# A two-layer Mamba, attention and mixture-of-experts kernel: layer 1's expert tiles from one list per expert instead of two, with its tables, stores and finishing rearranged and the scan's first turn and drain reordered

**Profiler page.** The page is one execution under the profiler, slowest core; times in us unless marked ns, Lnnn a source line. Parts: engine busy times, 40 slices in busy tenths (PEclk is TensorE's granted clock), DMA queues, the critical chain, the costliest instruction groups (busy, mean ns, idle before and its releaser), DMA issues.

```text
span 1379.6 us, 30210 instructions
## 1 busy us (share of the span) xinstructions
PE 1307.0 (95%) x10668; PEld 1040.2 (75%) x10684; DVE 889.9 (65%) x3032; ACT 570.2 (41%) x1208; POOL 661.4 (48%) x801
## 2 busy tenths in 40 slices
PE   7999999999999999999998889999999989999996
PEld 5888889888888888767776656666666556899985
DVE  4667534555555555499999678787878763433366
ACT  2222122222222222466767455565655544444441
POOL 2456423333333333455556134445454556777772
PEclk9999999999999999999999899999999999999998
DMA  9941941111111114611111000000000002233377
GB/s 341 222 58 32 91 103 47 47 47 47 48 50 47 51 47 161 196 47 46 46 45 31 16 17 9 18 17 10 17 10 17 10 10 51 96 102 102 113 245 250
DMA packets 77445, 102.04 MB, mean 74 GB/s; under 512 B 13021, under 2 KB 65260, under 8 KB 77312
## 3 DMA queue, kind: packets, MB, share of 16 engines
q1 hardware_dynamic: 59200, 62.35, 17.7%
q0 software_dynamic: 18112, 37.93, 8.6%
HBM read 64.26 MB, written 35.98 MB: 73 GB/s over the span
## 4 chain that ended last, share of the span: by engine, by line
PE 83%; DVE 11%; issue 3%; POOL 2%; ACT 1%; DMA 1%; SPq 0%; DVEq 0%; ACTq 0%; POOLq 0%
PE score L1907 48%; PE mixed L1907 18%; PE side L1907 10%; DVE score L1751 4%; PE side L2156 2%; PE side L1917 1%; PE mixed L2367 1%; DVE ARENA L1759 1%; DVE WGU L1751 1%; DVE X L1864 1%; DMA sh_gu<-in_sh_gu 1%; PE side L2082 0%; DVE ARENA L1770 0%; DVE stats L1214 0%; POOL y_rows L852 0%
## 5 line engine op out<-in xcount | busy, mean ns | idle before, releaser
L1751 DVE CUSTOM_DVE_ANT_0 score<-score,future_b 128x128 f32<-128x128 f32 (+1 forms) x512 | 167.5, 389 | 63.2 <-PE score L1907 62.8
L844 POOL DMA_INDIRECT XN<-xn_rows,slot_tok x84 | 86.6, 1031 | 212.6 <-PE side L2156 192.5
L852 POOL DMA_INDIRECT y_rows<-sh_gu,slot_row x144 | 144.7, 1005 | 76.2 <-ACT sh_gu L1086 39.8
L883 POOL TENSOR_SCALAR_AFFINE_SELECT ARENA<-ARENA 128x256 f32<-128x256 f32 x256 | 97.9, 406 | 155.1 <-ACT ARENA L1128 154.5
L1907 PE MATMUL score<-xT,HT 128*128 128x128 f32 x912 | 167.2, 275 | 0.0
L1128 ACT ACTIVATE ARENA<-score 128x768 f32<-128x768 f32 x128 | 103.9, 811 | 134.2 <-PE score L1907 134.0
L1907 PE MATMUL score<-ARENA 32*128 32x256 f32 (+1 forms) x2048 | 126.9, 354 | 23.8 <-DVE WGU L1751 12.8
L782 POOL DMA_INDIRECT lists<-token_no,w_in x128 | 125.2, 978 | 33.8 <-issue 30.3
L1086 ACT ACTIVATE sh_gu<-mixed 128x256 f32<-128x256 f32 x144 | 55.2, 383 | 205.0 <-PE mixed L1907 205.0
L817 POOL TENSOR_TENSOR WGU<-tri_le,DT 128x1024 bf16<-128x1024 bf16 x48 | 102.4, 2148 | 71.7 <-PE mixed L1907 59.3
L1907 PEld LDWEIGHTS score<-xT,HT 128*128 128x128 f32 x912 | 133.9, 192 | 0.0
(11 more groups left out here) (307 smaller groups left out, 2860.0 us busy)
## 6 DMA issues: line engine op xcount, KB each, us to landing
WGU<-in_gu SPq DMA_DIRECT2D x8, 1024.0 KB, 15.0
WGU<-y_rows SPq DMA_DIRECT2D x32, 256.0 KB, 2.9
ARENA<-y_rows SPq DMA_DIRECT2D x32, 256.0 KB, 4.0
xn_rows<-XN SPq DMA_DIRECT2D x24, 256.0 KB, 2.9
X<-in_u SPq DMA_DIRECT2D x16, 256.0 KB, 6.8
ARENA<-in_dn SPq DMA_DIRECT2D x8, 512.0 KB
x_parked<-X SPq DMA_DIRECT2D x4, 1024.0 KB
X<-x_parked SPq DMA_DIRECT2D x4, 1024.0 KB
```

The costliest lines, as they stand in the source:

```text
L844: x["got"][j % ring].mark(eng.indirect_dma_start(XG[l][j % ring], None, xn_rows[l], bass.IndirectOffsetOnAxis(slot_tok[:, col:col + 1], 0)))
L852: x["out"][j % YRING[l]].mark(eng.indirect_dma_start(y_rows[g], bass.IndirectOffsetOnAxis(slot_row[:, col:col + 1], 0), yo(l, j), None))
L883: ins = eng.affine_select(out=m, in_=m, compare_op=ALU.is_ge, fill=0.0, base=0, pattern=[[0, 2], [1, P]], channel_multiplier=-1)
L1751: ins = eng.tensor_tensor_reduce(s, s, future, -1.0, BIG, ALU.add, ALU.min, NM[:, c, j, at:at + 1])
```

**Timings so far.**

- time, median of 3 runs: 1375.13 us (1374.94 to 1377.04)
- the profiled execution's own time: 1381.35 us
- its span, which all rows are from: 1379.6 us
- TensorE busy: 1307.0 us (95%)
- VectorE, ScalarE, GpSimd busy: 889.9, 570.2, 661.4 us (65%, 41%, 48%)
- chain that ended last, by engine: PE 83%, DVE 11%, issue 3%, POOL 2%, ACT 1%, DMA 1%
- layer 0's scan, layer 1's tiles: about 568 to 775 us, about 1154 to 1357 us of the span

**Reference program.**

```python
xn = _layernorm(x)
x = x + mamba(xn) + moe0(xn)
xn = _layernorm(x)
x = x + causal_attention(xn) + moe1(xn)

def moe1(xf):                      # E = 8, K = 2, I = 128, shared width 256
    scores = softmax(xf @ gate_w.T)
    topk_w, topk_i = top_k(scores, 2);  topk_w = topk_w / topk_w.sum()
    eo = (silu(xf @ wg[e]) * (xf @ wu[e])) @ wd[e]       # for each expert e
    y  = sum of topk_w[e] * eo over the two chosen experts
    return y + (silu(xf @ sg) * (xf @ su)) @ sd
```

**Modification.**

- Layer 1 has one list per expert over all 16 sequences. At least 40 tiles (`FULL`, rounded down to a multiple of 8) are full from the first 12 sequences alone, and their part of the table is made first; the rest, in up to two segments per expert, is made when the last sequence has been placed. There are at most 71 tiles.
- The tables of the first part are made in four pieces spread over two turns of attention (`full_counts`, `full_starts`, `table_row`, `table_tiles`); those of the second part by new functions (`rest_starts`, `rest_rows`, `rest_tiles`) with more operations.
- The stores follow the gathers by 14 tiles at first and by 9 at the end. The shared experts come in turns 2, 7, 13, ..., 70. Ten sequences are finished in turns 61 to 74, and the remaining finishes and gate products behind the last tile are interleaved. SyncE asks for the rows of eight sequences as soon as tiles 0 to 54 are stored, where it asked for two and then for one more after each output.
- In the scan's first turn sequence 0's state and its outputs go ahead of the next convolution and projection; in its drain one `combine` moves from before the gate of sequence 14 to behind it.

```diff
 SPLIT = 12
-NH = (SPLIT * SEQ * TOPK + E * (P - 1)) // P
-NL = ((NSEQ - SPLIT) * SEQ * TOPK + E * (P - 1)) // P
 AHEAD = 8
-PAD = -NH % AHEAD
-assert PAD == -NL % AHEAD
-N1 = NH + NL
+FULL = -(-(SPLIT * SEQ * TOPK - E * (P - 1)) // P) // AHEAD * AHEAD
+SPAN = (SPLIT * SEQ * TOPK + E * (P - 1)) // P
+N1 = (NTOK * TOPK + E * (P - 1)) // P
+TILE_COLS = N1 + -N1 % AHEAD
 WHOLE_COLS = WHOLE + -WHOLE % AHEAD
 BLOCK_COLS = QUARTERS * MIXED + -QUARTERS * MIXED % AHEAD
-UPS = {6 * n - 4: n for n in range(1, 14)}
-FINALS = {NH + 8 + 2 * n: n for n in range(8)}
+UPS = {2 + 17 * (n - 1) // 3: n for n in range(1, 14)}
+FINALS = {SPAN + 6 + 3 * n // 2: n for n in range(10)}
 EARLY = len(UPS) + 1
 BEHIND = 7, 14
 CATCH_UP = 50
+CLOSEST = 9
...
     PARTS = [Part(0, 0, 0, NT, WHOLE, 0, 0, bank[6], 0),
-             Part(1, 1, 0, SPLIT * CH, NH, 0, 0, bank[4], LIST_AT),
-             Part(2, 1, SPLIT * CH, NT - SPLIT * CH, NL, NH, NH + PAD, bank[3], 0)]
+             Part(1, 1, 0, SPLIT * CH, FULL, 0, 0, bank[4], LIST_AT),
+             Part(2, 1, SPLIT * CH, NT - SPLIT * CH, N1 - FULL, FULL, FULL, bank[3], 0)]
...
@@ -710,24 +716,22 @@
             if r.n >= len(FY):
                 FY[u % len(FY)].wait(eng, r.n // len(FY) * TOPK - 1)
             for k in range(TOPK):
-                FY[u % len(FY)].mark(eng.dma_start(YF[u][k], y_of(2 if r.n >= SPLIT else 1, r.n, k)))
+                FY[u % len(FY)].mark(eng.dma_start(YF[u][k], y_of(1, r.n, k)))
         def store_out(r):
             FC.wait(eng, r.n)
             FO[r.u].mark(eng.dma_start(x_out[:, bass.ds(r.n * CH, CH), :], X[:, bass.ds(r.n * CH, CH), :]))
-        inside = len(FINALS)
-        stored_tiles(1, NH - 1)
-        for n in range(2):
+        stored_tiles(1, SPAN - 1)
+        for n in range(YDEEP):
             load_y1(of(n))
-        for n in range(inside):
+        for n in range(YDEEP):
             store_out(of(n))
-            load_y1(of(n + 2))
-        for n in range(inside + 2, SPLIT):
-            load_y1(of(n))
+            if n + YDEEP < SPLIT:
+                load_y1(of(n + YDEEP))
         stored_tiles(1, N1 - 1)
         for n in range(SPLIT, NSEQ):
             load_y1(of(n))
-        for n in range(inside, NSEQ):
+        for n in range(YDEEP, NSEQ):
             store_out(of(n))
...
                 for u in range(2):
                     N[1]["stored"][u].wait(eng, NSEQ // 2 - 1)
-            if j == NH:
+            if j == FULL:
                 eng.wait_ge(s_slots, 3)
             if j < N1:
                 gather_tile(1, j)
-            if j == 7:
+            if j == AHEAD1 - 1:
                 fetch_lists(2)
-            lag = max(BEHIND[1] - max(j - CATCH_UP, 0), BEHIND[0])
+            lag = max(BEHIND[1] - max(j - CATCH_UP, 0), CLOSEST)
             for n in range(stored, j - lag + 1):
                 store_tile(1, n)
                 stored = n + 1
...
         def mamba(new, conv, r, old):
             if r:
-                if not starts(r):
+                if not is_start(r):
                     decays(r)
                 turned_b(r)
+            if r and is_start(r):
+                z_silu(r)
+                state_copy(r)
             if conv:
                 conv_silu(conv)
-            if new and not starts(new):
+            if new and not is_start(new):
                 conv_first(new)
-            if r:
+            if r and is_start(r):
+                table_of(ACT.Exp)
+            elif r:
                 z_silu(r)
                 if isinstance(r.n, int) and r.n == NSEQ - 1:
                     norm_copies(of(0))
...
+        def second_share():
+            tt(rs[:, 4, :], rs[:, 1, :], rs[:, 0, :], ALU.subtract).then_inc(s_m21, 1)
+        def full_counts():
+            RT[1]["rkc"].wait(eng, SPLIT // 2 - 1)
+            link(tt(ex[:, 0, :], run_e, list_e, ALU.subtract))
+            ts(ex_i[:, 0, :], ex[:, 0, :], 0.0, None, ALU.add)
+            link(ts(ex_i[:, 1, :], ex[:, 0, :], float(P - 1), None, ALU.add))
+            ts(ex_i[:, 0, :], ex_i[:, 0, :], 7, None, ALU.arith_shift_right)
+            link(ts(ex_i[:, 1, :], ex_i[:, 1, :], 7, None, ALU.arith_shift_right))
+            link(eng.tensor_copy(ex[:, 6:8, :], ex_i[:, :, :]))
+        def full_starts():
+            link(tt(txe[:, 0, :, :], upto_e, ex[:, 6, :].unsqueeze(1).broadcast_to([P, E, E]), ALU.mult))
+            link(eng.tensor_reduce(ex[:, 2, :], txe[:, 0, :, :], AX.X, ALU.add))
+            link(tt(ex[:, 5, :], ex[:, 2, :], ex[:, 6, :], ALU.subtract))
+            link(stt(ex[:, 3, :], ex[:, 2, :], float(FULL), ex[:, 5, :], ALU.min, ALU.subtract))
+            link(ts(ex[:, 3, :], ex[:, 3, :], 0.0, None, ALU.max))
+        def rest_starts():
             link(ts(ex_i[:, 0, :], ex[:, 0, :], float(P - 1), None, ALU.add))
             link(ts(ex_i[:, 0, :], ex_i[:, 0, :], 7, None, ALU.arith_shift_right))
             link(eng.tensor_copy(ex[:, 1, :], ex_i[:, 0, :]))
-            link(tt(txe[:, 0, :, :], upto_e, ex[:, 1, :].unsqueeze(1).broadcast_to([P, E, E]), ALU.mult))
-            link(eng.tensor_reduce(ex[:, 2, :], txe[:, 0, :, :], AX.X, ALU.add))
+            eng.tensor_copy(seg_first[:, 0, :], ex[:, 3, :])
+            eng.tensor_copy(seg_first[:, 1, :], ex[:, 7, :])
+            tt(seg_len[:, 0, :], ex[:, 7, :], ex[:, 3, :], ALU.subtract)
+            link(tt(seg_len[:, 1, :], ex[:, 1, :], ex[:, 7, :], ALU.subtract))
+            link(tt(txe, upto_e.unsqueeze(1).broadcast_to([P, 2, E, E]),
+                    seg_len.unsqueeze(2).broadcast_to([P, 2, E, E]), ALU.mult))
+            link(eng.tensor_reduce(seg_end, txe, AX.X, ALU.add))
...
+        segs = lambda v, first, end: v.rearrange("p k e -> p (k e)")[:, first:end]
+        def rest_rows():
+            last = 2 * E - 1
+            ts(segs(seg_past, 0, last), segs(seg_end, 0, last), part_no[:, 0:1], None, ALU.is_le)
+            link(tt(segs(seg_len, 0, last), segs(seg_row, 1, last + 1), segs(seg_row, 0, last), ALU.subtract))
+            link(tt(segs(seg_past, 0, last), segs(seg_past, 0, last), segs(seg_len, 0, last), ALU.mult))
+            link(eng.tensor_reduce(tx[:, 0:1], segs(seg_past, 0, last), AX.X, ALU.add))
+            link(tt(tx[:, 1:2], tx[:, 0:1], segs(seg_row, 0, 1), ALU.add))
+            link(tt(tx[:, 2:3], tx[:, 1:2], part_no[:, 0:1], ALU.add))
+            ts(tx_i[:, :], tx[:, 2:3], 0.0, float(E * NTOK // P - 1), ALU.add, ALU.min).then_inc(s_lidx, 1)
+        def rest_tiles():
+            at, n, last = FULL, TILE_COLS - FULL, 2 * E - 1
+            cmp = w_out[:, :, :].rearrange("p k n -> p (k n)")[:, 0:n * last].rearrange("p (n s) -> p n s", s=last)
+            link(tt(cmp, iota_j[:, 0:n].unsqueeze(2).broadcast_to([P, n, last]),
+                    segs(seg_end, 0, last).unsqueeze(1).broadcast_to([P, n, last]), ALU.is_ge))
+            link(eng.tensor_reduce(tile_e[:, 0:n], cmp, AX.X, ALU.add))
+            link(eng.tensor_copy(tile_expert[:, at:at + n], tile_e[:, 0:n]))
+            link(ts(tile_expert[:, at:at + n], tile_expert[:, at:at + n], E - 1, None, ALU.bitwise_and))
+            eng.drain().then_inc(s_placed, 1)
         def table_tiles(g):
...
@@ -1705,13 +1766,15 @@
         def mamba(new, conv, r, old):
             if old:
                 gate_y(old)
+            if r and is_start(r):
+                scan_parts(r)
             if conv:
                 conv_taps(conv)
-            if r:
+            if r and not is_start(r):
                 scan_parts(r)
             if old:
                 add_y(old)
-            if r:
+            if r and not (isinstance(r.n, int) and r.n == NSEQ - 2):
                 combine(r)
         def combine(r):
@@ -1783,24 +1846,29 @@
             if b and b.v == 1:
                 pick_experts(1, b.i, [1])
             if d and not b:
-                table_index(2)
-            if a and a.n == SPLIT + 1:
-                table_row(1)
-                next_lists()
+                second_share()
+                table_starts(2)
+                table_row(2)
             if b:
                 maxima(b, 0, 1)
+            if a and a.n == SPLIT + 1:
+                full_counts()
             if b and not a:
                 place_tokens(1, NSEQ // 2 - 1)
             if b:
                 maxima(b, 1, 0)
+            if a and a.n == SPLIT + 1:
+                full_starts()
             if c and c.n == 4:
                 M["add"].wait(eng, NSEQ - 1)
                 combine(of(NSEQ - 1))
             if b:
                 maxima(b, 1, 1)
+            if a and a.n == SPLIT + 1:
+                table_row(1)
+            if a and a.n == SPLIT + 2:
+                table_tiles(1)
             if o and not d:
-                for i in range(FF[1]["ni"]):
-                    gate_product(1, of(0), i, True)
                 add_down(1, of(0))
             if o:
                 add_out(o)
...
-                table_starts(1)
-            if a and a.n == SPLIT + 1:
-                table_tiles(1)
+            if d and not b:
```

(113 more changed lines are left out.)

**Effect.** New time over old: 0.9894, so faster.

| | before | after |
|---|---|---|
| time, median of 4 runs | 1376.09 us (1374.94 to 1379.22) | 1362.11 us (1359.68 to 1366.95) |
| the profiled execution's own time | 1381.35 us | 1361.20 us |
| its span | 1379.6 us | 1359.4 us |
| TensorE busy | 1307.0 us | 1286.8 us |

The ratio is 0.9894, with a 95% interval from 0.9865 to 0.9923: the kernel is about 14 us faster. The two profiled executions lie 20.2 us apart, since the one of before took 5 us more than the median of its timed runs and the one of after 1 us less; a sum over their stages explains the 20.2 us of the profiles, of which the medians show 14.0.

The account below looks back on a forecast made before the run. TensorE was taken to bound the tile stage. The terms -10.8 - 1.6 - 2 + 1.3 - 3.5 + 1 summed to -15.6 us, forecasting 1359.5 us, with a range of 1353.5 to 1364.5.

Parts of the forecast that it names:

- Seven tiles and as many turns out, 1.55 us each: Tile stage: seven tiles and turns without a shared expert leave TensorE's path, saving 10.8 us.
- 1.6 us back from a late gather: Near the tile stage's end: gathering two tiles further ahead recovers the 1.6 us that two cycles took beyond 2 x 14.45.
- only 1.3 us charged for ten finishes in fourteen turns: Late tile turns: finishes beside weight copies, and loads asked for at once, hold some turns up, costing 1.3 us.
- 3.5 us for the scan's start and drain: Scan: the reordering wins 3.5 us, at most the 9.2 us that TensorE idles at start and drain.
- The scan's first turn: Scan's start: TensorE idles 4.5 of 29.0 us, but most serial steps stay; its gain is within the 3.5 us counted.
- One microsecond lost to the longer table work between attention's maxima: Attention: the longer table work on VectorE between the maxima costs about 1 us.
- Two microseconds from the tail: Tail: two finishes leave and others are interleaved with the shared pair; 2 of 3.6 us are counted as saved.
- All ten finishes exposed, 1376 us: Tile turns: late rows and queued weight copies expose 17.9 us in place of 1.3, giving 1376.1 us; slower had chance 0.03.

**Why the time fell by about as much as predicted, and which terms were wrong.**

The main cause is the smaller number of tiles: 71 in place of 78, each worth a turn of TensorE of 1.55 us, 10.8 us in all, of which 7.3 us were left in the tile stage (191.8 to 184.5 us). With eight tiles left out of the kernel before, and scan and attention as they were, the same stage fell by 10.8 us and the tail grew by only 0.5 us. The rest is the scan's drain (4.4 to 7.1 us), its start (0.2 to 2.0 us), the first tile table in pieces (2.5 us) and the tail (2.8 us). At their lower values these make 17.2 us; the medians fell by 14.0, with an interval of 10.6 to 18.6. The prediction of 1359.5 us lay 2.6 us under the measured 1362.11, and that it came so near is in part luck: the tile stage gave 3.8 us less than its terms (7.3 where 10.8 + 1.6 - 1.3 = 11.1 were counted), while the scan gave 1.1 to 5.6 us more than its 3.5, and the first table won 2.5 us where 1 us was to be lost.

- **Seven tiles and as many turns out, 1.55 us each.** Right. TensorE set the pace of the turns before and after: a turn took 1.55 us in both traces, and six turns with a shared expert 14.45 and 14.46 us.
- **The step that failed most: 1.6 us back from a late gather, and only 1.3 us charged for ten finishes in fourteen turns.** This net gain of 0.3 us was a loss of 2.4. The late gather did go: no gather stands in the chain of waits of the kernel after there. But with the finishes cut to 8 of 256 columns, and all loads and stores in place, the turns from 58 to the late pair (the shared experts left for behind the last tile) took 39.3 us in place of 44.0, so at least 4.7 us of them are VectorE's. In the kernel before the end of the stage had lost about 2.3 us by the same measure (60.7 us from turn 56 to the late pair, where 39.3 us and nine turns and one shared expert more, 13.9 + 5.2, would make 58.4). A finish of 1.79 us, a weight copy of 0.42 and a product of 0.28 do not fit into one turn of 1.55 us, and a finish stood in two turns running. VectorE's total over the fourteen turns was no guide, since weight copies wait behind a finish in the engine's order and the next tile's matmuls start 0.10 us behind the copy. A further 1.1 us went in the earlier turns: the cycle from turn 13 to turn 19, in which the second part's tile comparisons are made, took 16.3 us where 14.5 was usual; that they are its cause was not tried.
- **3.5 us for the scan's start and drain.** Too small, and for a reason that the prediction left out: it counted TensorE's idle time, 4.5 us at the start and 4.7 in the drain, and took their sum of 9.2 us as the most there was to win. The profiles' 2.0 + 7.1 = 9.1 us stay just under that sum, but the drain alone gave 7.1 where 4.7 were idle. In the drain TensorE's busy time fell as well, from 29.4 to 24.8 us with the same matmuls, because the granted clock no longer dropped. With the combine put back before the gate of sequence 14, the drain took 31.45 us in place of 27.0. Of that 4.4 us, 2.8 are the combine's own (1.45 + 0.49 us and the waits around them), and the rest is matmuls at a lower clock behind TensorE's wait: in the kernel before TensorE idled for 3.4 of the 10 us from 753 to 763 us, and the clock stood at 0.63 in the second half of them and at 0.50 in the next 5 us. The Trainium skill, in the section "Part 1: The HAM clock gate (the "warmup" mystery)" of its page "TensorE: Matmul & The Clock Gate", says that "the default state is throttled, and activity releases the throttle", at 1.2 and 2.4 GHz. The trace agrees with the two speeds: the eight matmuls behind that wait took 3.78 us at a granted clock of 0.50, and 1.92 us at 1.00 in the kernel after.
- **The scan's first turn**, part of the same 3.5 us. Putting sequence 0's state and outputs first does take 1.9 us of TensorE's waiting out, but only one execution of four kept the gain: the start took 36.3 us at a granted clock of 1.00 in the profile of after and 38.2 us at 0.91 in three others, against 38.4, 38.4 and 39.4 us in three with the old order.
- **One microsecond lost to the longer table work between attention's maxima.** Wrong in sign for the first part's table. There are more operations, but they no longer stand together ahead of the maxima that TensorE waits for. With the first table's work put back into blocks that stretch of attention took 95.0 us in place of 92.0. Operations were counted where their place in the order mattered.
- **Two microseconds from the tail**, for finishes that leave it and work that is interleaved. About right: 19.9 us after and 22.6 before, and 19.5 to 20.1 us in three executions more with the new order behind the last tile. What each of the two gave was not tried. The chain behind the last tile is still store, load and finish, shown here in the chain of waits of the kernel after:

```profile
1341.31 2.37 DMA y_rows<-sh_gu,slot_row
...
1345.13 4.74 DMA ARENA<-y_rows
...
1349.96 0.89 DVE X L1932 x2
```

- **All ten finishes exposed, 1376 us**, the way to a slower kernel. Its mechanism, weight copies that queue behind finishes, is what happened, but at a smaller price: of the 10.3 us that the finishes with 8 columns are shorter, 4.7 us came off the turns.

The first 560 us of the program, which the change does not touch, took 2.3 us more in the profiled execution of after. In the seven profiled executions of all kernels they took 558.5 to 569.4 us, so 2.3 us is within their spread.

**What to carry to other kernels.**

Price work on a helper engine by what stands behind it in that engine's order within one turn, not by the engine's total over many: 2.49 us of VectorE in a turn of 1.55 us costs TensorE time although VectorE is idle a turn later. Where TensorE waits for one to three microseconds, look at the granted clock of what follows as well, since the slow matmuls there can cost as much again (1.7 to 4.3 us beside a wait of 2.8 here); so its idle time is no bound on what a reordering can win. When executions of one kernel differ by more than the effect, cut the traces at the same instructions and compare stage by stage.

**What the runs showed of the hardware.**

How far the clock falls varies from one execution to the next with one order of work. With the same first turn of the scan, TensorE's next twelve projections took 2.86 us in one execution and 4.85 us in another. The stretch of attention around the first tile table, made in pieces, took 92.0 us in three executions and 93.3 in a fourth. The drain in the old order took 31.45, 31.58 and 34.11 us. TensorE's mean granted clock was 0.989 to 0.997 over the four runs of the kernel after, and the two at 0.997 were the two fastest (1359.68 and 1361.20 us), the one at 0.989 the slowest (1366.95 us).
